# Expert block: the low stream's 64-row remainder product as two 64-row products in two row groups

### What is the reference?

```python
h = tokens(x)                                         # (16, 37, 192)
h = h + scan_block(layernorm(h))                      # state-space scan, 64 states, 384 channels
h = h + L0_ffn(layernorm(h))                          # 8 experts, hidden width 768
h = h + attention(layernorm(h))                       # 12 heads of 16
h = h + L1_ffn(layernorm(h))                          # 8 experts, hidden width 384

# L0_ffn: every token through every expert, weighted by a gate (zero where it isn't chosen)
hid = gelu(einsum('sd,edh->esh', xf, w1) + b1[:, None, :])
out = einsum('esh,ehd->esd', hid, w2) + b2[:, None, :]
y = einsum('es,esd->sd', gate, out)                   # L1_ffn the same, with the top 2 gates
```

### Which lines change?

The low stream's remainder goes into rows 0 to 63 and a second time into rows 64 to 127. For one token half the product uses rows 0 to 63 with the weights' high part there; for the other half it uses rows 64 to 127 with a copy of that high part in a new tile, w1_up. Both come after the 8 other products of the block. The copy is made by ScalarE for the first two experts and by VectorE for the others. At the layer's start ScalarE casts the first expert's weights ahead of the layer norm, then the stream's parts, and then the rest; GpSimd waits with the second expert's split until the stream's parts are there. The first expert's weights of either layer are loaded in the block before (late in the scan, and at the start of attention) into tiles of their own. In the scan block the copies of B and C go from ScalarE to VectorE, the order of ScalarE's work before the scan and of the row and x loads is another, and the parts of x for the second half are made before the scan's steps.

```diff
@@ -161,6 +161,18 @@
         wo = sb("wo", [128, NG, D])
         s_attz = sem("att_weights_zeroed")
         s_attw = sem("att_weights")
+        w1_first = sb("w1_first", [128, 2, H0])
+        w2_first = sb("w2_first", [128, H0 // 128, D])
+        s_w1f = [sem(f"moe{n}_w1_first") for n in range(2)]
+        s_w2f = [sem(f"moe{n}_w2_first") for n in range(2)]
+
+        def load_first(sp, layer):
+            W1, W2 = ((A["L0_ffn_w1"], A["L0_ffn_w2"]), (A["L1_ffn_W1"], A["L1_ffn_W2"]))[layer]
+            H = (H0, H1)[layer]
+            sp.dma_start(w1_first[:, 0, 0:H], W1[0, 0:128, :]).then_inc(s_w1f[layer], 16)
+            for at in (0, 64):
+                sp.dma_start(w1_first[at:at + 64, 1, 0:H], W1[0, 128:D, :]).then_inc(s_w1f[layer], 16)
+            sp.dma_start(w2_first[:, 0:H // 128, :], W2[0].rearrange("(m p) d -> p m d", p=128)).then_inc(s_w2f[layer], 16)
 
         build_tokens(nc, A, sem, sb_in, bank, locals())
...
@@ -610,35 +623,36 @@
                 blocks_of_96(0, DI)
                 for m in range(KB):
                     store_x(0, m)
+                store_rows(0)
                 x_stored(0, False)
                 load_x(0, 0)
-                store_rows(0)
-                x_stored(0, True)
-                load_x(0, 1)
                 sp.wait_ge(s_wr[0], 16)
                 load_rows(0)
-                load_x(0, 2)
+                x_stored(0, True)
+                for j in range(1, BY_DMA // 2):
+                    load_x(0, j)
                 store_x_rows(0)
                 store_rows(1)
                 store_x_rows(1)
                 sp.wait_ge(s_wr[0], 48)
                 load_x_rows(0)
-                sp.wait_ge(s_wr[1], 48)
-                load_rows(1)
-                load_x_rows(1)
-                store_rows(2)
-                store_x_rows(2)
                 for b in range(1, B):
                     for j in range(BY_DMA // 2):
                         sp.wait_ge(s_sc, STEPS * (b - 1) + 2 * j + 2)
                         if b == HB:
                             x_stored(1, j > 0)
                         load_x(b, j)
-                        if j == 0 and b <= KB:
-                            store_x(1, b - 1)
-                        if j == 1 and b + 2 < B:
-                            store_rows(b + 2)
-                            store_x_rows(b + 2)
+                        if b == 1 and j == 0:
+                            sp.wait_ge(s_wr[1], 48)
+                            load_rows(1)
+                            load_x_rows(1)
+                        if j == (1 if b == 1 else 0) and b + 1 < B:
+                            store_rows(b + 1)
+                            store_x_rows(b + 1)
+                        if j == 1 and 2 <= b < 2 + KB:
+                            store_x(1, b - 2)
+                        if j == 1 and b == B - 4:
+                            g["load_first"](sp, 0)
                     if b + 1 < B:
                         sp.wait_ge(s_wr[(b + 1) % 2], 48 * ((b + 1) // 2 + 1))
...
@@ -828,11 +842,6 @@
                     act.wait_ge(s_r1, piece)
                     act.copy(parts[:, 1, m, a:b], v[:, m, a:b]).then_inc(s_mid, 1)
 
-                def copy_bc(p, which):
-                    a, b = HALVES[p]
-                    act.wait_ge(s_pj, PBC + 2 * p + which + 1)
-                    act.copy((Bs, Cs)[which][:, a:b], half_bank(2 * p + which, 0)).then_inc(s_bc, 1)
-
                 def copy_b(b):
                     act.wait_ge(s_bc, 2 * (b // HB) + 2)
...
@@ -864,8 +873,8 @@
                     a, b = HALVES[p]
                     from_one(act, s_xs, LO * p + which - 1)
                     act.wait_ge(s_dtc, dt_chain(FIRST, KB * (p + 1)))
-                    src = v if which == MID else dtx
-                    act.copy(x_parts[:, which // 2, :, a:b], src[:, 1:KB, a:b]).then_inc(s_xs, 1)
+                    src = v[:, 1:KB, 0:HT] if which == MID else dtx[:, 1:KB, a:b]
+                    act.copy(x_parts[:, which // 2, :, a:b], src).then_inc(s_xs, 1)
 
                 def skip_y(m):
                     act.wait_ge(s_y96, 7 * 16)
@@ -886,23 +895,25 @@
                 x_part(0, HI)
                 for i in range(KB):
                     softplus_ln(1, i)
-                for m in range(KI):
-                    silu_z(0, m)
-                for which in range(2):
-                    copy_bc(0, which)
+                silu_z(0, 0)
+                part_hi(1, 0)
+                silu_z(0, 1)
+                x_part(0, MID)
+                silu_z(0, 2)
+                part_hi(1, 1)
+                part_mid(1, 0)
+                silu_z(0, 3)
                 copy_b(0)
-                x_part(0, MID)
-                for which in range(2):
-                    copy_bc(1, which)
-                for i in range(KB):
-                    part_hi(1, i)
-                    silu_z(1, i)
-                    if i:
-                        part_mid(1, i - 1)
-                silu_z(1, KI - 1)
+                part_hi(1, 2)
+                part_mid(1, 1)
+                x_part(1, HI)
+                part_mid(1, 2)
+                for m in range(2):
+                    silu_z(1, m)
+                x_part(1, MID)
+                for m in range(2, KI):
+                    silu_z(1, m)
                 act.activation(y_tok[0:P, 0, 0:1], a_neg[0:P, :], ACT.Exp)
-                part_mid(1, KB - 1)
-                x_part(1, HI)
                 act.wait_ge(s_cz, 3)
                 for n in range(ALL):
...
@@ -917,10 +928,8 @@
                             copy_b(b + 1)
                     for i in x_jobs(n - 1):
                         copy_spread(b, i)
-                    if n == 1:
-                        x_part(1, MID)
-                    if n < 2 * KI and n % 2:
-                        skip_y(n // 2)
+                    if n in SKIP_AT:
+                        skip_y(SKIP_AT.index(n))
                 copy_y(B - 1)
 
...
@@ -960,15 +969,17 @@
                     a, b = HALVES[p]
                     pool.wait_ge(s_xs, LO * p + which - 1)
                     if which == R1:
-                        pool.wait_ge(s_lo, KB * (p + 1))
-                        pool.tensor_tensor(v[:, 1:KB, a:b], dtx[:, 1:KB, a:b], x_parts[:, 0, :, a:b],
+                        pool.wait_ge(s_lo, KB)
+                        pool.tensor_tensor(v[:, 1:KB, 0:HT], dtx[:, 1:KB, a:b], x_parts[:, 0, :, a:b],
                                            ALU.subtract).then_inc(s_xs, 1)
                     else:
-                        pool.tensor_tensor(x_parts[:, 2, :, a:b], v[:, 1:KB, a:b], x_parts[:, 1, :, a:b],
+                        pool.tensor_tensor(x_parts[:, 2, :, a:b], v[:, 1:KB, 0:HT], x_parts[:, 1, :, a:b],
                                            ALU.subtract).then_inc(s_xs, 1)
 
                 x_rest(0, R1)
                 x_rest(0, LO)
+                x_rest(1, R1)
+                x_rest(1, LO)
                 pool.wait_ge(s_lo, 2 * KB)
                 for n in range(ALL):
                     b, c = divmod(n, STEPS)
@@ -981,10 +992,6 @@
                     x = xs[:, c, :].rearrange("p (f t) -> p f t", t=T)
                     pool.tensor_tensor(x, x, bb[:, b % 2, :].unsqueeze(1).to_broadcast([128, GRP, T]),
                                        ALU.mult).then_inc(s_u, 1)
-                    if n == 1:
-                        x_rest(1, R1)
-                    if n == 3:
-                        x_rest(1, LO)
                     if b >= 2 and c == 1:
                         gate_y(b - 2)
...
@@ -1017,6 +1024,11 @@
                     dve.tensor_tensor(dtx[:, m, a:b], dt[:, m, a:b], xp[:, m, a:b], ALU.mult).then_inc(s_dtc, 1)
                     dve.wait_ge(s_dtc, dt_chain(DTX, piece))
                     dve.memset(dt[:, m, a:b].rearrange("p (b t) -> p b t", t=T)[:, :, 0:1], 0.0).then_inc(s_dtc, 1)
+
+                def copy_bc(p, which):
+                    a, b = HALVES[p]
+                    dve.wait_ge(s_pj, PBC + 2 * p + which + 1)
+                    dve.tensor_copy((Bs, Cs)[which][:, a:b], half_bank(2 * p + which, 0)).then_inc(s_bc, 1)
 
                 def rest_of_dt(p, i):
                     (a, b), m, piece = HALVES[p], i, KB * p + i + 1
@@ -1062,6 +1074,9 @@
                 part_lo(0, KB - 2)
                 correct(1, KB - 1)
                 part_lo(0, KB - 1)
+                for p in range(2):
+                    for which in range(2):
+                        copy_bc(p, which)
                 dve.wait_ge(s_xpa, KB)
                 for i in range(KB):
                     finish_dt(1, i)
@@ -1079,12 +1094,13 @@
                     if c == 0:
                         from_one(dve, s_y, b - 1)
                     if n == STEPS:
-                        dve.wait_ge(s_xpa, KB + KI)
                         dve.wait_ge(s_xs, 2 * LO)
                     dve.wait_ge(s_da, n + 1)
                     dve.wait_ge(s_u, n + 1)
```

(61 more changed lines are left out.)

### Where does the old version spend its time?

The page is one execution under the profiler, slowest core; times in us unless marked ns, Lnnn a source line. Parts: engine busy times, 40 slices in busy tenths (PEclk is TensorE's granted clock), DMA queues, the critical chain, the costliest instruction groups (busy, mean ns, idle before and its releaser), DMA issues. The chain is left out here.

```text
span 752.3 us, 13028 instructions
## 1 busy us (share of the span) xinstructions
PE 565.6 (75%) x5063; PEld 415.4 (55%) x5063; DVE 475.3 (63%) x601; ACT 367.5 (49%) x596; POOL 414.9 (55%) x318
## 2 busy tenths in 40 slices
PE   1959725676566655678637899999998888669997
PEld 1637402222222222234436889999985665469995
DVE  6254569999999999996277574444222561556442
ACT  1235777666666666663355144444402454553440
POOL 1040189999999999994445345554404020254551
PEclk9959856667856776777758699999995998579998
DMA  7042769989999899970630034210000000312300
GB/s 158 4 101 57 157 109 197 202 177 198 194 190 190 185 200 195 195 163 1 158 105 0 1 106 115 75 32 0 1 1 1 0 4 3 87 46 81 83 1 24
DMA packets 64554, 71.41 MB, mean 95 GB/s; under 512 B 39944, under 2 KB 55348, under 8 KB 64500
## 3 DMA queue, kind: packets, MB, share of 16 engines
q1 hardware_dynamic: 63424, 70.00, 42.4%
q10 hardware_dynamic: 1076, 0.68, 0.4%
HBM read 66.79 MB, written 2.96 MB: 93 GB/s over the span
## 5 line engine op out<-in xcount | busy, mean ns | idle before, releaser
L1086 DVE TENSOR_TENSOR_SCAN hs<-PS,xs 128x888 f32<-128x888 f32 x128 | 245.2, 1985 | 4.6 <-POOL xs L982 3.2
L982 POOL TENSOR_TENSOR xs<-xs,bb 128x888 f32<-128x888 f32 x128 | 241.8, 1950 | 10.1 <-DVE parts L1029 9.5
L1563 POOL TENSOR_TENSOR moe_hid_lo<-moe_hid,moe_hid_hi 128x592 fp32r<-128x592 f32 x72 | 109.2, 1540 | 121.5 <-ACT moe_hid_hi L1735 120.8
L911 ACT ACTIVATE PS<-PS,a_neg 128x864 f32<-128x864 f32 x128 | 124.0, 970 | 45.4 <-PE PS L690 45.3
L690 PE MATMUL PS<-rows_bc,sel 12*128 12x444 bf16 x256 | 57.7, 449 | 78.9 <-DVE hs L1086 78.2
L1741 ACT ACTIVATE moe_hid<-PS,VB 128x592 f32<-128x592 f32 x72 | 54.3, 756 | 117.0 <-PE PS L1608 108.1
L1608 PE MATMUL PS<-moe_x_hi,moe_w_hi 128*128 128x296 f32 x288 | 89.2, 320 | 19.1 <-issue 16.6
L1625 PE MATMUL PS<-moe_w_hi,moe_hid_hi 128*128 128x192 f32 (+1 forms) x360 | 100.8, 280 | 0.9 <-DVE moe_gT L1850 0.9
L1625 PE MATMUL PS<-moe_w_lo,moe_hid_hi 128*128 128x192 f32 (+1 forms) x360 | 100.6, 279 | 0.0
L1625 PE MATMUL PS<-moe_w_hi,moe_hid_lo 128*128 128x192 f32 (+1 forms) x360 | 100.3, 279 | 0.0
L714 PE MATMUL PS<-hs,c_diag 128*32 128x192 f32 x1184 | 94.9, 456 | 0.0
(11 more groups left out here) (255 smaller groups left out, 845.6 us busy)
## 6 DMA issues: line engine op xcount, KB each, us to landing
xs<-x_rows SPq DMA_DIRECT2D x96, 444.0 KB, 6.4
moe_w<-in_L_ffn_w SPq DMA_DIRECT2D x8, 576.0 KB, 5.3
moe_w<-in_L_ffn_w SPq DMA_DIRECT2D x8, 384.0 KB, 3.4
moe_w<-in_L_ffn_w SPq DMA_DIRECT2D x16, 192.0 KB, 4.1
moe_w<-in_L_ffn_W SPq DMA_DIRECT2D x8, 288.0 KB, 3.1
img<-in_x SPq DMA_DIRECT2D x3, 576.0 KB, 7.0
moe_w<-in_L_ffn_W SPq DMA_DIRECT2D x8, 192.0 KB, 2.4
moe_w<-in_L_ffn_W SPq DMA_DIRECT2D x16, 96.0 KB, 2.5
```

The lines of the kernel that those rows point to most:

```text
L911: act.activation(d, d, ACT.Exp, scale=a_neg[:, 0:1]).then_inc(s_da, 1)
L982: pool.tensor_tensor(x, x, bb[:, b % 2, :].unsqueeze(1).to_broadcast([128, GRP, T]), ALU.mult).then_inc(s_u, 1)
L1086: dve.tensor_tensor_scan(hs[:, b % 2, :, :, c].rearrange("p f t -> p (f t)"), decay_ps(n), xs[:, c, :], 0.0, ALU.mult, ALU.add).then_inc(s ...
L1563: pool.tensor_tensor(hid_p[s][1][:, m, :], hid[(s * MC + m) % 3][:, :], hid_p[s][0][:, m, :].bitcast(F32), ALU.subtract).then_inc(s_hlo, 1)
```

### How long did it take before?

| | before |
|---|---|
| time, median of 3 runs | 757.63 us (746.37 to 761.24) |
| the profiled execution's own time | 754.01 us |
| its span | 752.3 us |
| TensorE busy, matmul | 565.6 us (75%) |
| VectorE busy | 475.3 us (63%) |
| GpSimd busy | 414.9 us (55%) |
| ScalarE busy | 367.5 us (49%) |
| mean granted TensorE clock | 0.803 |
| TensorE busy, 450 to 500 us (expert layer 0) | 50.00 of 50.00 us, clock 1.00 |
| TensorE busy, 665 to 752 us (expert layer 1) | 80.01 of 87.00 us, clock 0.95 |

### Did it help?

New time over old: 1.0142, so slower.

| | before | after |
|---|---|---|
| time, median | 757.52 us (746.37 to 761.24, 4 runs) | 766.53 us (764.21 to 766.71, 4 runs) |
| ratio to before, 95% interval | | 1.0142 (1.0097 to 1.0187) |
| the profiled execution's own time, span | 754.01, 752.3 us | 766.71, 765.0 us |
| TensorE busy, matmul | 565.6 us | 575.1 us |
| mean granted TensorE clock | 0.803 | 0.805 |

What follows compares the result with a forecast made beforehand. The prediction took TensorE as the limit in both expert blocks. Pair 8, layer starts 8 and 2, scan 5, less 2 for GpSimd made 21 us faster, so 737 us, range 724 to 750 (faster 0.68, within 2% 0.29, slower 0.03).

Steps and rivals of the forecast that it cites:

- the pair of half-array products: Expert blocks: two remainder products side by side save most of one slot of ten, 72 slots at 0.13 us, counted 8 us.
- The failed step: Expert blocks: the scan's two 444-column products took 0.36 us together, about one product's time, so most of a slot goes.
- The strongest way to the other side: Expert blocks: shape switch costs 0.2 us for each of 72 pairs, GpSimd's splits undo the start: 758 us; slower 0.03.
- The scan: Scan block: first step about 3 us sooner, 4.6 us of idle time inside its chain; 5 us saved together.
- The starts of the expert layers: Expert layer starts: weights loaded earlier and stream's parts first cut TensorE's idle time, 8 us in layer 0, 2 in layer 1.
- GpSimd in the steady part: Expert blocks: GpSimd at 1.54 us a block against 1.17 for nine slots may stall TensorE, 2 us back.

### Why was the prediction wrong?

**The main cause: the pair of half-array products costs time where a gain of 8 us was forecast.** The forecast was 21 us faster (757.6 to 737 us), and the kernel came out about 10 us slower. The low stream's 64-row remainder had been two products over all 128 rows in each block of 128 hidden columns. The change makes it a pair of 64-row products in two row groups. The prediction reasoned that the scan has two 444-column products in two row groups that take 0.36 us together, so the two 64-row products would take one slot of 0.13 us instead of two, less a little (a slot is the time between the starts of two products that follow each other). With the pair put into the old kernel and nothing else changed, the kernel took 766.5 us against 755.8 (ratio 1.0159, 1.0078 to 1.0240), as much loss as the whole change gives (766.5 against 757.5, ratio 1.0142). With the pair taken out of the changed kernel and the rest kept, it took 754.8 us against 755.0 (ratio 1.0066, 0.9998 to 1.0134). Putting the pair in costs 11 us by the medians and 12 by the ratio. Taking it out saves 9 to 12 us by the medians and 6 by the ratios, whose intervals overlap. So the sign is sure, and the size lies between 6 and 12 us.

**The failed step** was reading the scan's pair as a price, with the cost of the change of shape at next to nothing. In the row read, those products start after TensorE has stood idle for 0.62 us, so nothing shows there of what a change of shape costs between products. In the expert product the pair stands between whole-array products that follow each other every 0.135 us. The trace after the change has 0.23 us from the last whole-array product to the pair, 0.33 to the next whole-array one and 0.24 to the second, 0.80 us for three steps that would be 0.40. A hidden block came to 1.61 us instead of 1.35. The weight loads show where: normally a load starts 0.13 us ahead of its product, beside the product before it; at both changes of shape it starts together with its own product. The Trainium skill, TensorEngine Tiling (Array Packing), section Key Properties, says that changing the tiling mode drains TensorE, and that different tiles can load weights and multiply in parallel. The trace fits both: the two 64-row products start at the same time, and the steps around them are longer.

**The overlap itself was right.** With both 64-row products in the same rows, the way from whole-array to whole-array product was 0.69 us instead of 0.56, so two row groups do hide 0.13 us of the second one. With two pairs side by side (40 stretches instead of 72) the kernel took 761.6 us, 5.0 less, a block took 1.43 us, and the second pair lasted 0.29 us a product, where the first has 0.40. It is the change of shape that costs, not the shape. Even so the block stayed above 1.35 us.

**The size.** 0.26 us for 72 blocks would be 19 us. Here an expert's first products make its hidden columns, and its second products use them. The first two experts' 18 blocks lie in the openings (from a layer's start to its first second product), most of which wait for routing anyway; the 54 others make 14 us, an estimate. With and without the pair, and the rest of the change in place, the stretches from the first to the last second product differ by 7.7 us in layer 0 and 4.3 in layer 1, 12 together. Between the kernels before and after, layer 0 shows only 2.0 us of this, because TensorE's granted clock was 0.50 for 10 us and 0.76 for the next 10 of that stretch before the change and 1.00 after it. The strongest way to the other side named in the prediction was just this switch, at 0.2 us a pair in place of the slot saved. It measured 0.40 us over the nine slots left, which is 0.26 more than the ten; the cost was known as a possibility, priced at half and given too small a chance.

**The scan: 5 us sooner was forecast, it ended 8 us later.** The first step did come 6 us sooner (93.3 against 99.5 us; 94.9 to 95.9 us in the other traces with this order of the scan block), but VectorE's waits before the scan's 128 steps grew from 4.6 to 19.7 us. The part overlooked was the early load of the expert weights, put into a stage whose DMA engines were busy 91% of the time between 150 and 340 us before the change. It is issued from 284 us on; between there and 303 us the x rows took 10.8 us from issue to landing (median) where they had taken 6.4, and the scan waits 5.4 us for them. Moved ahead of the scan's steps, the same load left no such gap: that kernel took 759.3 us, 7.2 less (ratio to before 1.0047, 1.0004 to 1.0090, which lies clear of the 1.0097 to 1.0187 of the whole change), and the expert layer started at 362.7 us, as before the change. With the old scan block and this load kept the gap was 8.0 us and the kernel took 772.1, so the new order of stores is not the main cost. The sooner first step, though, gained nothing by the layer's start in either trace: later waits, most of them for the x rows, took it back. What made the rest of the waits inside the scan, some 10 us in the changed kernel, stays open.

**The starts of the expert layers: 10 us forecast, little kept.** TensorE's first expert product of layer 0 does come 14.3 us after the layer's start instead of 25.3, 11 us sooner. Then this appears (the waits of TensorE, 385 to 430 us, after the change; us in total, times, longest):

```profile
PE PS L1629 <- ACT moe_hid L1772: 6.9, 1, 6.9
PE PS L1617 <- DVE moe_cnt L1835: 2.4, 4, 1.4
```

ScalarE takes its work in the program's order, and its first activation stands behind the routing's exponential, which waits for VectorE. VectorE before the change and after it (timeline, start of layer 0; the first two columns are the start and the duration in us):

```profile
388.09 2.03 DVE L1780 TENSOR_SCALAR moe_digits<-moe_digit 128x8 int32<-128x8 f32 x10
390.15 0.20 DVE L1785 TENSOR_REDUCE moe_m<-PS 128x5 f32<-128x40 f32 x1
```

```profile
385.32 9.81 DVE L1813 TENSOR_SCALAR moe_digits<-moe_digit 128x8 int32<-128x8 f32 x10
395.17 0.20 DVE L1818 TENSOR_REDUCE moe_m<-PS 128x5 f32<-128x40 f32 x1
```

and GpSimd after it:

```profile
385.46 1.83 POOL L1564 TENSOR_TENSOR moe_w_lo<-moe_w,moe_w_hi 128x768 fp32r<-128x768 f32 x1 [7.65 <-ACT moe_w_hi L1749]
387.38 1.82 POOL L1568 TENSOR_TENSOR moe_w_hi<-moe_w,moe_w_hi 64x768 fp32r<-64x768 f32 x1
389.27 2.65 POOL L1577 TENSOR_TENSOR moe_w_lo<-w_first,moe_w_hi 128x1152 fp32r<-128x1152 f32 x1
391.88 2.60 POOL L1577 TENSOR_TENSOR moe_w_lo<-moe_w,moe_w_hi 128x1152 fp32r<-128x1152 f32 x1
```

Ten operations on 8 columns take 9.81 us instead of 2.03, just while GpSimd makes the weights' low parts. Before the change GpSimd had done this work when they began. In the trace four of the ten are slow (1.80, 1.66, 2.48 and 2.53 us, the others 0.17), and each of the four ends within 0.04 us of the end of one of GpSimd's four splits. All six traces with the new order at the layers' start have this, 9.4 to 9.5 us busy; the two with the old order, the kernel before and the one with the pair alone, have 1.7. No run moved the splits alone. The Trainium skill, SBUF — State Buffer, section SBUF: two separate sides, describes an exclusive lock on a port pair that VectorE and GpSimd share, held for a whole instruction, for some kinds of VectorE operation. The rows fit that, though no run tells whether these ten are of such a kind. So of 11 us in layer 0 4.7 stayed at the first second product. The pair takes nothing of them: with the pair alone the opening took 56.1 us, as before the change. In layer 1 the opening grew from 30.5 to 35.7 us. With the pair alone it took 33.6, so some 3 us of this are the pair's, and part of the rest goes with a lower granted clock (0.59 on average against 0.66).

**GpSimd in the steady part**, priced at 2 us against the change, was no limit: from the first to the last second product of either layer TensorE never waits for it. The whole of the change without the pair and with the load moved was not run; 759.3 us less the pair's 6 to 12 would be about 747 to 754, an estimate.

### What carries over to other kernels?

In a dense stream of matmuls, price a product of another array shape by what happens at both of its edges, here 0.26 us for a pair between whole-array products, and not by a pair that stands behind idle time. Put products of one shape together, enough of them that the slots saved exceed the edges; one pair per eight whole-array products wasn't, and two pairs in a row to sixteen weren't either (2.85 us for two blocks against 2.70). A prefetch belongs in a stage whose DMA engines are free, and work moved to start sooner must be followed to what it then runs beside. Look at the granted clock of a stretch in both traces before taking their difference for the change's cost.

### What did the runs show of the hardware that was not expected?

A whole-array product behind half-array products starts 0.33 us after them and the next one 0.24 us later, where the step is 0.135 us, and the weight load then starts with its product instead of 0.13 us ahead. Two pairs in a row are 0.24 us apart, like the first two whole-array products behind a change of shape; no run has a third pair, so whether pairs would reach the step of the dense stream stays open. A 128 x 8 operation on VectorE took up to 2.53 us (0.17 is normal) beside GpSimd's splits, and ended when a split ended.
